# Second weights of the top-2 experts: loaded per visit, not kept on chip

**Trace summary.** How to read it: one execution, slowest core, us unless ns; L and a number is a source line. 1 busy time by engine, 2 the same in 40 slices (tenths; PEclk the granted TensorE clock), 3 DMA queues, 4 the chain that set the end, 5 groups by cost and what they waited for, 6 DMA issues and landing times.

```text
span 1302.7 us, 23898 instructions
## 1 busy us (share of the span) xinstructions
PE 1134.3 (87%) x8296; PEld 1042.6 (80%) x8296; DVE 919.8 (71%) x1964; ACT 804.1 (62%) x1611; POOL 657.6 (50%) x581
## 2 busy tenths in 40 slices
PE   4789999988879999999969953999999999999950
PEld 2678787877758888888868753999999999999950
DVE  5677888677656666666537755877878878787857
ACT  3656566653336565565537533787877777778846
POOL 2434442443255555666344774366566654445336
PEclk8668999999989999999988866999999999999985
DMA  6544332321345686777558972245454533333239
GB/s 203 200 147 150 135 138 107 105 71 46 122 146 149 162 236 183 195 190 191 112 126 285 294 226 60 42 64 79 73 83 67 86 54 56 54 55 58 46 86 241
DMA packets 148295, 166.83 MB, mean 128 GB/s; under 512 B 28528, under 2 KB 129008, under 8 KB 146128
## 3 DMA queue, kind: packets, MB, share of 16 engines
q1 hardware_dynamic: 112176, 122.02, 28.9%
q0 software_dynamic: 35040, 42.75, 20.2%
q10 hardware_dynamic: 960, 0.54, 0.1%
HBM read 114.74 MB, written 50.53 MB: 127 GB/s over the span
## 4 chain that ended last, share of the span: by engine, by line
PE 68%; DVE 13%; ACT 6%; issue 6%; POOL 5%; DMA 2%; ACTq 0%; SPq 0%; DVEq 0%; POOLq 0%
PE quad L2013 15%; PE pb L2032 13%; PE quad L1200 13%; PE pb L1215 7%; PE quad L298 4%; PE pb L352 4%; DVE Dm L527 2%; PE pb L366 2%; POOL dSL L1882 2%; ACT Dm L839 1%; PE quad L1994 1%; PE pb L264 1%; PE quad L1480 1%; PE pb L1185 1%; ACT gl L2159 1%
## 5 line engine op out<-in xcount | busy, mean ns | idle before, releaser
L2077 DVE TENSOR_TENSOR wl<-W,wh 128x1024 fp32r<-128x1024 f32 x156 | 188.3, 1228 | 78.0 <-ACT gl L2159 55.6
L2197 POOL DMA_INDIRECT dOUT<-y,es x71 | 134.8, 1898 | 198.6 <-DVE y L2109 185.9
L2032 PE MATMUL pb<-wh,hh 128*128 128x256 f32 x568 | 164.4, 289 | 0.5 <-DVE hl L2096 0.2
L2032 PE MATMUL pb<-wh,hl 128*128 128x256 f32 x568 | 160.6, 283 | 0.0
L2032 PE MATMUL pb<-wl,hh 128*128 128x256 f32 x568 | 160.6, 283 | 0.0
L1346 POOL DMA_INDIRECT dACC<-ye,idxJ x64 | 100.3, 1567 | 103.7 <-ACT ye L1310 54.7
L2159 ACT ACTIVATE gl<-quad,b1c 128x256 f32<-128x256 f32 (+1 forms) x312 | 124.7, 451 | 19.4 <-PE quad L2013 19.1
L2130 ACT CAST wh<-W 128x1024 fp32r x117 | 122.0, 1048 | 22.0 <-DVE Q L1766 8.2
L2013 PE MATMUL quad<-xh,wh 128*128 128x256 f32 (+1 forms) x624 | 125.5, 283 | 8.2 <-ACT hh L2164 6.7
L2013 PE MATMUL quad<-xl,wh 128*128 128x256 f32 (+1 forms) x624 | 125.4, 283 | 0.0
L2013 PE MATMUL quad<-xh,wl 128*128 128x256 f32 (+1 forms) x624 | 125.4, 283 | 0.0
(11 more groups left out here) (288 smaller groups left out, 3165.2 us busy)
## 6 DMA issues: line engine op xcount, KB each, us to landing
MB<-dM SPq DMA_DIRECT2D x16, 1024.0 KB, 5.3
W<-in_W SPq DMA_DIRECT2D x16, 1024.0 KB, 9.5
wraw<-in_Wg SPq DMA_DIRECT2D x16, 512.0 KB, 6.5
wraw<-in_Wu SPq DMA_DIRECT2D x16, 512.0 KB, 7.9
wraw<-in_Wd SPq DMA_DIRECT2D x16, 512.0 KB, 5.3
b2c<-in_b SPq DMA_DIRECT2D x39, 128.0 KB, 3.3
xp<-in_x SPq DMA_DIRECT2D x16, 256.0 KB, 5.4
cT<-in_ctxT SPq DMA_DIRECT2D x16, 256.0 KB, 4.9
```

The source lines that it names most:

```text
L2032: ins = pe.matmul(bank.t[:, 0:256], a_[s][:, c, 128 * tt:128 * tt + 128], b_[n % 3][:, 256 * c:256 * c + 256], start=half == 0 and m == 0, ...
L2077: v.tensor_tensor(w_dst(wl[n % 3], kind), w_src(expert(i), kind, half), w_dst(wh[n % 3], kind), ALU.subtract).then_inc(*v_t.up("w", n))
L2197: g.indirect_dma_start(out=dOUT[:, :], out_offset=bass.IndirectOffsetOnAxis(ap=es[i % 6][:, tt, 1:2].bitcast(U32), axis=0), in_=y1[i % 2][ ...
```

**Starting point.**

- time, median of three runs: 1310.1 us
- span of the profiled execution: 1302.7 us
- TensorE busy: 1134.3 us (87%)
- VectorE busy: 919.8 us (71%)
- ScalarE busy: 804.1 us (62%)
- GpSimd busy: 657.6 us (50%)
- DMA moved: 166.83 MB, mean 128 GB/s

**Reference program.**

```python
    def _L1_xattn_ref(Q, K):
        scores = jnp.einsum('btd,bsd->bts', K, K)
        Lq = Q.shape[1]
        mask = jnp.tril(jnp.ones((Lq, Lq), dtype=scores.dtype))
        scores = scores * mask[None, :, :]
        Q_proj = jnp.einsum('bts,bsd->btd', scores, Q)
        return Q + Q_proj

    def _L1_ffn_ref(x, Wg, bg, W1, b1, W2, b2, gamma, beta):   # E 8, D 256, H 1024
        logits = jnp.einsum('btd,de->bte', x, Wg) + bg
        top2_vals, top2_idx = jax.lax.top_k(logits, 2)
        scores = jax.nn.softmax(top2_vals, axis=-1)
        onehot = jax.nn.one_hot(top2_idx, E, dtype=x.dtype)
        combine = jnp.einsum('btk,btke->bte', scores, onehot)
        h = jnp.einsum('btd,edh->bteh', x, W1) + b1[None, None]
        h = jax.nn.gelu(h, approximate=False)
        y = jnp.einsum('bteh,ehd->bted', h, W2) + b2[None, None]
        out = jnp.einsum('bted,bte->btd', y, combine)
        return _layer_norm(x + out, gamma, beta)

    x = x + _L0_xattn_ref(_layernorm(x, axis=-1), ctx_1024, ...)
    x = x + _L0_ffn_ref(_layernorm(x, axis=-1), ...)
    x = x + _L1_xattn_ref(_layernorm(x, axis=-1), ctx_1024)
    x = x + _L1_ffn_ref(_layernorm(x, axis=-1), ...)
```

**Change tried.** The eight loads of W2 in linear attention are taken out. In the last expert stage SyncE loads the 1 MB of the visit's expert into one of three buffers of 8 KB a partition, as soon as the visit three before has used its buffer. ScalarE and VectorE wait for the visit's own load and read the buffer, not the resident tile. The host lays W2 out so that a partition's 8 KB are contiguous. A gap as large as the resident tile keeps the places of linear attention's buffers.

```diff
         M6 = Mem()
-        W2 = M6.sb("W2", [128, E1, 8, D])
         te = M6.sb("te", [128, 2, VISITS], I32)
...
         M4 = Mem()
+        M4.sb("gap", [128, E1, 8, D])
...
-                for x in W2_AT.get(i, ()):
-                    sp.dma_start(W2[:, x, :, :], A["W2"][x].rearrange("(k p) f -> p k f", p=128)).then_inc(*w2_ld.up(x, by=16))
...
         M7 = Mem()
+        w2r = M7.ring("w2r", 3, [128, 2048])
...
-        def w_src(r, kind, half):
-            if kind == 1:
-                return w1f[:, bass.ds(r * 2, 2), 512 * half:512 * half + 512]
-            return w2f[:, bass.ds(r * 2048 + 1024 * half, 1024)]
+        def w1_src(r, half):
+            return w1f[:, bass.ds(r * 2, 2), 512 * half:512 * half + 512]
+
+        def w2_src(i, half):
+            return w2r[i % 3][:, 1024 * half:1024 * half + 1024]
...
+                src = w1_src(expert(i), half) if kind == 1 else w2_src(i, half)
                 if (kind, half) == (2, 1):
-                    v.tensor_copy(w_dst(wh[n % 3], kind), w_src(expert(i), kind, half)).then_inc(*v_t.up("wh", n))
+                    v.wait_ge(*w2_ld[i % 3].of(i))
+                    v.tensor_copy(w_dst(wh[n % 3], kind), src).then_inc(*v_t.up("wh", n))
...
-                    if n == 2:
-                        a.wait_ge(*w2_ld.all())
                     if n >= 3:
                         a.wait_ge(*pe_t.of(*freed(n - 3)))
-                    a.copy(w_dst(wh[n % 3], kind), w_src(expert(i), kind, half)).then_inc(*a_t.up("w", n))
+                    if kind == 2:
+                        a.wait_ge(*w2_ld[i % 3].of(i))
+                    src = w1_src(expert(i), half) if kind == 1 else w2_src(i, half)
+                    a.copy(w_dst(wh[n % 3], kind), src).then_inc(*a_t.up("w", n))
...
+            def second_w(i):
+                r = sp.value_load(te[0:1, 0, ORDER[i]:ORDER[i] + 1], min_val=0, max_val=E1 - 1)
+                if i >= 3:
+                    sp.wait_ge(*v_t.of("w", UNIT[i - 3, 2, 1]))
+                sp.dma_start(w2r[i % 3][:, :], A["W2"][bass.ds(r, 1), :, :].rearrange("a p c -> (a p) c")).then_inc(*w2_ld[i % 3].up(i, by=16))
+
             sp.wait_ge(*sx_st.all())
             sp.wait_ge(*v_r3.of("full tiles"))
-            for i in range(VISITS + 2):
+            for i in range(VISITS + 3):
+                if i >= 3:
+                    second_w(i - 3)
                 if i < VISITS:
                     entries(i)
-                if i >= 2:
+                if 2 <= i < VISITS + 2:
                     biases(i - 2)
...
-        "W2": i["L1_ffn_W2"], "b2": i["L1_ffn_b2"],
+        "W2": i["L1_ffn_W2"].reshape(E1, 8, 128, D).transpose(0, 2, 1, 3).reshape(E1, 128, 8 * D), "b2": i["L1_ffn_b2"],
```

More of the change, by code:

```diff
@@ L1441, in build @@
         ln_ld, beta_st = sig("final_w_loaded"), sig("beta_added")
-        r3_ld, w2_ld, init_st, pad_st = sig("top2_w_loaded"), sig("w2_loaded"), sig("slots_cleared"), sig("pads_cleared")
+        r3_ld, init_st, pad_st = sig("top2_w_loaded"), sig("slots_cleared"), sig("pads_cleared")
         sl_g, v_sl = sig("pool_empty_slots"), sig("dve_empty_slots")
@@ L1910, in x_in @@
                 sp.dma_start(x2[j % 4][:, :, :], by_chunk(dACC[pair_rows(j), :])).then_inc(*x2_ld[j % 4].up(j, by=16))
-            W2_AT = {x: (x,) for x in range(E1)}
             sp.wait_ge(*pe_ex.of("x", E0 - 1, 3))
@@ L1958, in build @@
         w1f = W1[:, :, :, :].rearrange("p x k f -> p (x k) f")
-        w2f = W2[:, :, :, :].rearrange("p x k f -> p (x k f)")
         es_ld, b1_ld = ring("tile_loaded", 6), ring("tile_b1_loaded", 6)
@@ L1962, in build @@
         b2_ld = ring("tile_b2_loaded", 4)
+        w2_ld = ring("tile_w2_loaded", 3)
         sy_st = sig("tile_y_added")
@@ L2076, in w_low @@
                     v.wait_ge(*a_t.of("w", n))
-                v.tensor_tensor(w_dst(wl[n % 3], kind), w_src(expert(i), kind, half), w_dst(wh[n % 3], kind),
-                                ALU.subtract).then_inc(*v_t.up("w", n))
+                v.tensor_tensor(w_dst(wl[n % 3], kind), src, w_dst(wh[n % 3], kind), ALU.subtract).then_inc(*v_t.up("w", n))
             def x_low(i):
```

**Effect.** Change in run time: -0.46%.

The changed kernel takes 1304.8 us, the median of 19 runs (1297.84 to 1309.05). The kernel before takes 1310.5 us in 19 runs beside them (1306.27 to 1312.71). The ratio is 0.9954, 95% interval 0.9941 to 0.9967: 6 us faster, a small gain that is clear of the noise.

What follows compares the result with a forecast made beforehand. TensorE was taken to set the pace in the last expert stage. Minus 2.5 us in linear attention, plus 2 at the stage's start and plus 1 in the visits came to about zero: 1310 us, range 1301 to 1320.

Steps and rivals of the forecast that it cites:

- the sum: Whole kernel: minus 2.5 us in linear attention, plus 2 at the last expert stage's start, plus 1 in its visits; about zero.
- TensorE sets the pace ... busy 97.74 of 100 us.: Last expert stage, 1000 to 1100 us: TensorE sets the pace, while the DMA engines are busy 0.41 of the time.
- In linear attention ... gives back 1 to 4 us.: Linear attention: eight 1 MB loads go, and the freer DMA gives back 1 to 4 us; minus 2.5 in the sum.
- At the stage's start ... 1 to 3 us, once.: Last expert stage's start: second-weight load lands at 804 to 808 us, ScalarE must copy it before its first gelu; 1 to 3 us.
- Cost there: 0 to 2 us: Steady visits of the last expert stage: three buffers give loads about 30 us lead, so no wait; 0 to 2 us.
- The rival: Last expert stage: late gathers or scatters hold TensorE 0.5 us in each of 39 visits, about 1330 us; slower side, chance 0.17.

**Why the time came out where it did.**

The prediction was 1310 us, 1301 to 1320, most likely within 0.5% of before. The time is 1304.8 us, a ratio of 0.9954 (0.9941 to 0.9967), inside the range. What was forecast is that loads per visit come out about even, and they do. The 6 us of gain have another cause, which the sum does not hold; that they stay inside the range is luck. Of the sum's three terms two measured zero and one 0.8 us.

**What made the kernel 6 us faster.** The diff moved one instruction of VectorE as a side effect of its new spelling. The read of the visit's expert number from the table into a register (0.30 us, then 0.19 and 0.02 us of register work) stood behind VectorE's wait for ScalarE's copy of the weights; now it stands ahead of it. With this move alone in the kernel before the ratio was 0.9941 (0.9921 to 0.9962). With all of the change but this move it was 0.9994 (0.9977 to 1.0012). Those two runs settle the cause.

**Why it counts in so few visits.** In visits of 256 rows TensorE has enough work to cover the read. In the seven of 128 rows it has half of it, and the path from VectorE's result through ScalarE's scale and copy to VectorE's subtraction sets the pace. TensorE waited in six of them inside the stretch, 6.7 us in all; between 830 and 1240 us it was busy 403.23 us before and 410.00 after. At one of them 1.21 us passed from the end of ScalarE's copy to the start of VectorE's subtraction before, and 0.15 after. The rest comes from ScalarE's own read of the table, in front of its copy: 0.82 to 1.01 us at three of the short visits before, at most 0.47 us after. TensorE was idle 0.81 us, as a mean, at the three short visits where that read took its usual 0.28 us, and 1.45 us at the other three; from these six, an estimate: 4.9 of the 6.8 us belong to VectorE's late read and 1.9 to the long reads of ScalarE. With VectorE's move alone ScalarE's longest read shrank to the same 0.47 us. Why a read takes 1 us there is open: it isn't the DMA traffic alone, since around the visit at 963 us it was 83 GB/s with the long read and 158 in the changed kernel without it; it isn't the table's place, since putting the table where the change has it left the long reads, and it isn't the late read of VectorE as such, since with two late reads in a row none of ScalarE's took over 0.47 us.

**"TensorE sets the pace ... busy 97.74 of 100 us."** True, and the missing 2.26 us were the answer. This is the step that failed: an idle share of 2% was taken as none, nobody asked in which visits it fell, and the new place of the read in the diff had no term. Over the stage it is 7 us, more than any term of the sum.

**"In linear attention ... gives back 1 to 4 us."** It gave nothing. The slots were finished at 791.21 us, 790.63 before, and with eight such loads put back the kernel was no slower (0.9938). The reason given for a small term, that no transfer of weights is in the chain there, was a reason for none.

**"At the stage's start ... 1 to 3 us, once."** It cost 0.8 us, and by another way. The load left at 799.57 us and ScalarE did wait for it, 0.9 us, but TensorE did not wait for ScalarE's copy: it had first weights to multiply by until 813 us. What held TensorE is that the first gather of rows lands in 4.32 us, 3.46 before; the first weight load travels beside it. TensorE's wait for that gather is 22.9 to 23.1 us in the kernels without loads per visit and 23.7 to 24.0 in those that ask for the first load behind the first entries.
**"Cost there: 0 to 2 us" for the loads in the visits.** It was zero, and three buffers were enough. The rival, late gathers at 0.5 us a visit, did not come at 154 GB/s; it begins further up. With a second load per visit that nobody waited for, 233 GB/s, gathers landed in 7.2 us in place of 3.5 and TensorE lost 6.2 us in the visits; the ratio was 1.0026. With a second load in front of the visit's own it was 1.0117: the pair takes about 14 us, twice 7.1, and a visit takes 12, and ScalarE waited 18.5 us in all for its weights.

**So the change itself,** loads per visit against resident weights, is neutral in time: 0.9994. It frees 40 KB of each partition in the last expert stage (24 KB in place of 64; in linear attention the gap keeps the 64) at 32.5 MB more traffic (199.35 against 166.83). The gain can be had without it: the kernel before with both engines' reads off the path took 1299.08 us, ratio 0.993 (0.9903 to 0.9957), with no idle time of TensorE in the visits.

**What to carry to other kernels.**

Look at where a read of a register from a table is emitted in an engine's own order: as an argument of the instruction that uses it, it stood here behind that instruction's wait and added its 0.5 to 0.7 us to the path; ahead of the wait it cost nothing that shows. In a stage that is 98% busy, ask in which visits the other 2% lie: the shortest tile shows which engine is next in line. And read a diff for the order of what it emits, not only for what it is meant to change: undo the incidental part alone before the main part gets the credit.

**What the runs showed of the hardware.**

A register read from SBUF on VectorE takes 0.30 us and, with its register work and gaps, holds the queue for about 0.7 us (965.9 to 966.62 at the short visit shown), while the engine has nothing to do. The Trainium skill, DMA: Bandwidth & Descriptors, section Latency and other measured facts, gives a floor of about 600 ns for a `tensor_load`, without saying on which engine or from where. The instruction of that name takes half of it in these rows, 0.30 us; only with its register work does it come to 0.5 to 0.7 us. On ScalarE the same read takes 0.28 us as a median, but 0.82 to 1.01 us at three of the short visits of the kernel before, and about as long at some in the changed kernel with the late read put back.

The margin was thinner than expected: a second late read turned waits in 6 visits into waits in 25 and cost 15 us, where the one late read, with ScalarE's long reads beside it, had cost 6 to 8. And the gathers went from 3.5 to 7.2 us as traffic went from 154 to 233 GB/s (to 6.1 us at 237 GB/s, with the two loads of a visit one after the other).
